# Transposing transfers for tokens and attention output, a paired start, and another order of the last superchunk

**Profile.** One profiled execution on the slowest core, in us unless ns is written; L12 is line 12 of the kernel. 1 busy time (PEld: TensorE's weight loads), 2 busy tenths in 40 slices (PEclk: granted clock), 3 DMA queues, 4 the chain that ended last, 5 costly groups with the idle time before them and its releaser, 6 DMA issues.

```text
span 1050.7 us, 20803 instructions; the slowest of 8 cores (1046.0 to 1050.7 us)
## 1 busy us (share of the span) xinstructions
PE 955.8 (91%) x7392; PEld 639.1 (61%) x7392; DVE 586.5 (56%) x1291; ACT 453.5 (43%) x913; POOL 156.1 (15%) x140
## 2 busy tenths in 40 slices
PE   0746799999999999999999999999999999999985
PEld 0523476767576676767576676757576676757552
DVE  2310665747566465846556465846556465846452
ACT  1221253444545453544545454544545354544522
POOL 2010202021121102021121102011121202011020
PEclk9976899999999999999999999999999999999996
DMA  9999722332231323342231333232231233223131
GB/s 147 177 161 170 110 41 92 61 91 42 69 85 44 83 45 92 54 99 41 67 86 28 90 56 92 46 107 41 61 86 27 92 60 91 42 48 64 22 82 50
DMA packets 67172, 79.86 MB, mean 76 GB/s; under 512 B 44272, under 2 KB 45552, under 8 KB 67072
## 3 DMA queue, kind: packets, MB, share of 16 engines
q0 software_dynamic: 12928, 31.98, 19.6%
q1 hardware_dynamic: 54144, 46.55, 17.2%
HBM read 68.53 MB, written 16.81 MB: 81 GB/s over the span
## 4 chain that ended last, share of the span: by engine, by line
PE 80%; issue 7%; DMA 5%; DVE 3%; ACT 3%; POOL 1%; DVEq 0%; ACTq 0%; SPq 0%; POOLq 0%
PE pD L324 39%; PE pD L312 30%; DMA wvt_sb<-wvt 4%; DVE o_bf L712 2%; ACT L981 2%; PE pT L502 2%; PE pO L486 1%; PE pO L489 1%; PE pT L515 1%; PE pO L446 1%; PE pL L426 1%; PE pO L439 1%; PE pA L473 1%; PE pA L396 1%; DVE wvt_sb L795 1%
## 5 line engine op out<-in xcount | busy, mean ns | idle before, releaser
L324 PE MATMUL pD<-wv_sb,xnT 128*128 128x512 bf16 x512 | 123.6, 386 | 10.4 <-DMA wv_sb<-wv 10.4
L312 PE MATMUL pD<-xk,wkt_sb 128*128 128x256 bf16 x1024 | 121.5, 275 | 6.5 <-DMA wkt_sb<-wkt 6.5
L324 PE MATMUL pD<-wvt_sb,kact 128*128 128x512 bf16 x512 | 120.0, 383 | 7.7 <-DVE wvt_sb L795 7.7
L324 PE MATMUL pD<-wrt_sb,xr 128*128 128x512 bf16 x512 | 115.9, 385 | 9.4 <-DMA wrt_sb<-wrt 9.4
L312 PE MATMUL pD<-xnT,wq_sb 128*128 128x256 bf16 x1024 | 122.9, 275 | 1.2 <-ACT xnT L902 1.2
L312 PE MATMUL pD<-xnT,wk_sb 128*128 128x256 bf16 x1024 | 119.6, 274 | 2.3 <-DMA wk_sb<-wk 2.3
L324 PE MATMUL pD<-wo_sb,oT 128*128 128x512 bf16 x512 | 118.4, 385 | 2.8 <-ACT oT L988 2.8
L312 PEld LDWEIGHTS pD<-xk,wkt_sb 128*128 128x128 bf16 x1024 | 98.9, 99 | 24.7 <-issue 9.8
L312 PEld LDWEIGHTS pD<-xnT,wq_sb 128*128 128x128 bf16 x1024 | 100.1, 98 | 18.9 <-issue 1.5
L263 POOL TENSOR_SCALAR xn_bf<-xb,negm,lnr 128x1024 bf16<-128x1024 f32 x32 | 54.4, 1703 | 380.9 <-ACT lnr L894 380.9
L312 PEld LDWEIGHTS pD<-xnT,wk_sb 128*128 128x128 bf16 x1024 | 100.3, 98 | 16.7 <-issue 2.5
(11 more groups left out here) (102 smaller groups left out, 1281.3 us busy)
## 6 DMA issues: line engine op xcount, KB each, us to landing
xb<-x SPq DMA_DIRECT2D x32, 512.0 KB, 4.3
F<-x POOLq DMA_DIRECT2D x32, 512.0 KB, 5.6
out<-F SPq DMA_DIRECT2D x32, 512.0 KB, 5.4
lbc<-lamrow SPq DMA_DIRECT2D x16, 256.0 KB, 5.0
wq_sb<-wq POOLq DMA_DIRECT2D x1, 2048.0 KB, 24.9
wk_sb<-wk POOLq DMA_DIRECT2D x1, 2048.0 KB, 25.7
wrt_sb<-wrt POOLq DMA_DIRECT2D x1, 2048.0 KB, 42.9
wv_sb<-wv POOLq DMA_DIRECT2D x1, 2048.0 KB, 41.7
```

The costliest lines, as they stand in the source:

```text
L312: m = e.matmul(out=bank[:, t2 * 256:(t2 + 1) * 256], lhsT=wt[:, d * 1024 + (2 * g + t2) * 128:d * 1024 + (2 * g + t2) * 128 + 128], rhs=sr ...
L324: m = e.matmul(out=bank[:], lhsT=src(d), rhs=wt[:, d * 1024 + h2 * 512:d * 1024 + h2 * 512 + 512], start=(d == 0), stop=(d == 7))
```

**Timings so far.**

| what | value |
|---|---|
| median time | 1049.55 us |
| time of the profiled execution | 1052.24 us |
| its span (slowest core) | 1050.7 us |
| TensorE matmuls, busy | 955.8 us (91%) |
| VectorE, ScalarE, GpSimd, busy | 586.5, 453.5, 156.1 us |
| granted TensorE clock, 75 to 100 us | 0.64 |
| granted TensorE clock, 172 to 234 us | 1.00 |
| PE busy, 26 to 100 us | 42.7 of 74 us |
| PE busy, 1000 to 1051 us | 34.0 of 51 us |
| kT<-k_sb, transposing transfer, x16, median to landing | 4.4 us |
| F<-x, x added by transfer, x32, median to landing | 5.6 us |
| out<-F, store, x32, median to landing | 5.4 us |

**Computes.**

```python
xn = (x - mean(x)) / sqrt(var(x) + 1e-5)
q, k, v = silu(xn @ Wq), silu(xn @ Wk), xn @ Wv            # 4 heads of 256
f = log_sigmoid(xn @ Wf) / 8;  s = 1 - exp(f)              # 4 heads of 64 slots
# for each token t:
hk = hk * exp(f) + k[:, None] * s;  p = softmax(q / 16 @ hk)
hv = hv * exp(f)[:, None] + s[:, None] * v;  o = p @ hv
attn = (o * rsqrt(mean(o * o) + 1e-5) * g_norm_w) @ Wo     # mean per head
xr = mu_r * xn + (1 - mu_r) * xn_prev                      # xn_prev: the token before
xk = mu_k * xn + (1 - mu_k) * xn_prev
ffn = sigmoid(xr @ W_r.T) * (relu(xk @ W_k.T) ** 2 @ W_v.T)
out = x + attn + ffn
```

**Patch.** Three things change.

1. From superchunk 2 on the normalised tokens, and for all superchunks the attention output, are transposed by transfers of SyncE's queue (xnT and oT get two buffers); TensorE's transposes and ScalarE's copies of them go. The wo blocks stand later in a superchunk, between the kf blocks.
2. Superchunks 0 and 1 run side by side: each weight is used for both before the next one is needed. wq and wvt are loaded by column halves, chunks 2 and 3 of x early, and wo right behind wvt; the gates of superchunk 1 have a bank of their own. The keys of superchunk 0 are transposed on TensorE. Buffers that are still idle hold the second set.
3. In the last superchunk q, k, v and kf come first, then the attention of both chunks with the wo of superchunk 14, then r, vf and the last wo. The output's scaling is split by chunk there.

The diff, cut to its core:

```diff
 # dense blocks
-    order = []
-    for s in range(ns):
...
+    order = [("q", g) for g in (0, 1, 4, 5, 2, 3, 6, 7)]
+    for kind in ("k", "r"):
+        order += [(kind, g) for g in range(8)]
+    order += [("v", g) for g in range(7)]
+    order += [("kf", g) for g in range(4)]
+    order += [("v", 7)]
+    order += [("vf", g) for g in range(4)]
+    order += [("kf", 4 + g) for g in range(4)]
+    order += [("wo", g) for g in range(4)]
+    order += [("vf", 4 + g) for g in range(4)]
 # SyncE
+            def tokens_by_feature(c):
+                s, j = c // 2, c % 2
+                w.wait_ge(S["g_xn"], c + 1)
+                w.wait_ge(S["t_v"], 4 * (s - 1))
+                w.wait_ge(S["t_f"], s - 1)
+                w.wait_ge(S["v_mixk"], 9 * (s - 1))
+                e.dma_start_transpose(out=xnT3[s % 2][:, :, 16 + j * 128:144 + j * 128],
+                                      in_=xn_bf[:, j * 1024:(j + 1) * 1024]).then_inc(S["d_xT%d" % j], 16)
+
+            def out_by_feature(c):
+                j = c % 2
+                w.wait_ge(S["v_osc"], 4 * c + 4)
+                w.wait_ge(S["t_wo"], 2 * (c - 1))
...
+                e.dma_start_transpose(out=oT[j][:].rearrange("p (i t) -> p i t", i=8), in_=o_bf[j][:]
+                                      ).then_inc(S["d_oT%d" % j], 16)
...
-            for s in range(NS):
+            last_gates(0)
+            load_x(4)
+            load_x(5)
+            for s in range(1, NS):
                 keys_by_token(s)
-                if s + 2 < NS:
-                    load_x(s + 2)
+                out_by_feature(2 * s - 2)
+                out_by_feature(2 * s - 1)
+                if s < NS - 1:
+                    tokens_by_feature(2 * s + 2)
+                    tokens_by_feature(2 * s + 3)
...
                 last_gates(s)
-                if s > 0:
-                    store(2 * s - 2)
-                    store(2 * s - 1)
+                store(2 * s - 2)
+                store(2 * s - 1)
 # GpSimd
-            load_w("wq")
+            load_half("wq", 0)
+            load_half("wq", 1)
             normalize(0)
-            for nm in ("wk", "wrt", "wf", "wv", "wkt", "wvt"):
+            load_w("wk")
+            normalize(1)
+            for nm in ("wrt", "wf", "wv", "wkt"):
                 load_w(nm)
+            load_half("wvt", 0)
+            load_half("wvt", 1)
+            load_w("wo")
 # TensorE, superchunks 0 and 1 from the gates on
+            gates(0)
+            scores(0)
+            gates(1)
+            for g in range(4):
+                v(0, g)
+            decays(0)
+            scores(1)
+            for g in range(3):
+                v(1, g)
+            slots_by_slot(0)
+            kf(0, 0)
+            kf(0, 1)
+            logits(0)
+            updates(0)
...
+            v(1, 3)
+            vf(0, 0)
...
+            decays(1)
+            updates(1)
+            weights_by_slot(1)
+            kf(1, 0)
+            token_weights(1)
+            scores(2)
+            kf(1, 1)
+            read_out(1)
...
+            wo(0, 0)
+            wo(0, 1)
+            weights_by_slot(2)
+            wo(1, 0)
+            wo(1, 1)
+            vf(1, 0)
...
 # TensorE, the middle superchunks
                 v(s, 0)
-                if old:
-                    out_by_feature(c0 - 2)
                 v(s, 1)
-                if old:
-                    wo(c0 - 2, 0)
-                    wo(c0 - 2, 1)
-                    out_by_feature(c0 - 1)
+                v(s, 2)
                 decays(s)
-                v(s, 2)
                 scores(c1)
-                if old:
-                    wo(c0 - 1, 0)
-                    wo(c0 - 1, 1)
                 kf(s, 0)
+                wo(c0 - 2, 0)
+                wo(c0 - 2, 1)
                 slots_by_slot(s)
                 kf(s, 1)
+                wo(c0 - 1, 0)
+                wo(c0 - 1, 1)
                 logits(c0)
 # TensorE, the last superchunk from the kf blocks on
+            kf(s, 2)
+            weights_by_slot(c0)
+            kf(s, 3)
+            token_weights(c0)
+            wo(c0 - 2, 0)
+            wo(c0 - 2, 1)
+            read_out(c0)
+            logits(c1)
+            wo(c0 - 1, 0)
+            wo(c0 - 1, 1)
+            weights_by_slot(c1)
+            r(s, 0)
+            token_weights(c1)
+            r(s, 1)
+            read_out(c1)
+            r(s, 2)
+            r(s, 3)
+            for g in range(4):
+                vf(s, g)
+            for c in (c0, c1):
                 wo(c, 0)
                 wo(c, 1)
 # VectorE
-            def halve_wvt():
-                w.wait_ge(S["d_wvt"], 16)
-                for n in range(4):
...
+            def halve_wvt(h2):
+                w.wait_ge(S["d_wvt%d" % h2], 16)
+                for n in (0, 1):
```

More of the change, by code:

```diff
@@ L191, in build_program, with q_cols, k_cols, r_cols @@
         PLACE = {kg: n for n, kg in enumerate(ORDER)}
+        COUNT = {kg: sum(1 for o in ORDER[:n + 1] if o[0] == kg[0]) for n, kg in enumerate(ORDER)}
+        q_first = F_sb[1][:].bitcast(BF16)
+        t_e1 = o_bf[1][:].bitcast(F32)
+        def q_cols(s, a, n):
+            return q_buf[:, a:a + n] if s else q_first[:, a:a + n]
+        def k_cols(s, a, n):
+            return k_buf[:, a:a + n] if s else oT[a // 1024][:, a % 1024:a % 1024 + n]
+        def r_cols(s, g):
+            return t_r[:, g * 512:g * 512 + 512] if s else xb[g // 2][:, g % 2 * 512:g % 2 * 512 + 512]
+        def x_of(c):
+            if c // 2 == 1:
+                return t_r[:, c % 2 * 1024:c % 2 * 1024 + 1024]
+            return F_sb[c % 2][:] if c // 2 == 2 else xb[c % 2][:]
+        def wait_x(w, s, j):
+            if s == 1:
+                w.wait_ge(S["d_y%d" % j], 16)
+            else:
+                w.wait_ge(S["d_x%d" % j], 16 * max(s, 1))
+        def F_of(c):
+            return F_sb[c % 2] if c > 1 else xb[c]
+        def gate_of(s):
+            return t_e1 if s == 1 else t_e[:]
+        def v_of(s):
+            return v_sb if s else xn_bf
+        def xr_of(s):
+            return kact if s == 1 else xr
+        def xk_of(s):
+            return xr if s == 1 else xk
+        def rms_before(s):
+            return s + (s > 0)
         def bank_of(kind, i):
@@ L517, in tokens_by_feature, with first_keys @@
                                     identity=identb[:])
                 m.then_inc(S["t_xT"], 1)
[L520 to L523, removed]
+            def first_keys(n):
+                w.wait_ge(S["s_k"], 2 * n + 2)
+                w.wait_ge(S["s_xT"], 4 + n)
+                for i in range(8):
+                    m = e.transpose(out=pT[:, i * 128:(i + 1) * 128],
+                                    in_=k_cols(0, n * 1024 + i * 128, 128), identity=identb[:])
+                m.then_inc(S["t_xT"], 1)
@@ new lines, in _ @@
+            first_tokens(0)
+            first_tokens(1)
+            q(0, 0)
+            q(0, 1)
+            first_tokens(2)
+            first_tokens(3)
+            q(1, 0)
+            q(1, 1)
+            for s in (0, 1):
+                q(s, 2)
+                q(s, 3)
+            for g in range(4):
+                k(0, g)
+            first_keys(0)
+            k(1, 0)
+            first_keys(1)
+            for g in (1, 2, 3):
+                k(1, g)
+            for s in (0, 1):
+                for g in range(4):
+                    r(s, g)
@@ new lines, in _ @@
+            gates(0)
+            scores(0)
+            gates(1)
+            for g in range(4):
+                v(0, g)
[8 more added lines that the diff above has]
+            updates(0)
+            kf(0, 2)
+            kf(0, 3)
+            weights_by_slot(0)
+            v(1, 3)
+            vf(0, 0)
+            token_weights(0)
+            vf(0, 1)
@@ L524, in _ @@
+            wo(1, 0)
+            wo(1, 1)
+            vf(1, 0)
+            token_weights(2)
+            vf(1, 1)
+            read_out(2)
+            logits(3)
+            vf(1, 2)
+            vf(1, 3)
+            for s in range(2, NS - 1):
+                c0, c1 = 2 * s, 2 * s + 1
                 q(s, 0)
-                if old:
-                    updates(c0 - 1)
-                    weights_by_slot(c0 - 1)
+                updates(c0 - 1)
+                weights_by_slot(c0 - 1)
                 q(s, 1)
@@ L575, in _ @@
                 vf(s, 3)
-            last = 2 * NS - 1
-            updates(last)
-            weights_by_slot(last)
-            token_weights(last)
-            read_out(last)
-            for c in (last - 1, last):
-                out_by_feature(c)
+            s, c0, c1 = NS - 1, NCH - 2, NCH - 1
+            q(s, 0)
+            updates(c0 - 1)
+            weights_by_slot(c0 - 1)
+            q(s, 1)
+            q(s, 2)
+            token_weights(c0 - 1)
+            q(s, 3)
+            k(s, 0)
+            read_out(c0 - 1)
+            for g in (1, 2, 3):
+                k(s, g)
+            gates(s)
+            scores(c0)
```

(252 more changed lines are left out.)

454 lines of the change are left out of this document (247 added, 207 removed).

**After the run.** Change in run time: -8.0%.

The changed kernel takes 966.29 us (median of 4 runs, 964.65 to 966.61) against 1049.66 us: the ratio is 0.920, 95% interval 0.9185 to 0.9217. That is 83.4 us less. The profiled executions took 1052.24 us before and 964.65 us after, 87.6 us apart, so terms read from the two traces add up to some 4 us more than the medians differ by.

The account below looks back on a forecast made before the run. The prediction took TensorE to bound the middle of the kernel. It summed 1049.55 - 35 (middle) - 22 (start) - 14 (end) = 978 us and said 977 us, range 962 to 996.

Parts of the forecast that it names:

- all three mechanisms: Middle: transposes to hidden transfers, 35 us; start: superchunk 1's work in stream gaps, 22 us; end: attention ahead, 14 us.
- 2.7 us from each superchunk: Middle: transposing transfers and later wo remove transposes and waits in thirteen superchunks, about 2.7 us each, 35 us together.
- The strongest way to the other side: Transposing transfers land late on their shared queue; 6 us waiting in each of 14 superchunks, about 1062 us; slower: chance 0.03.
- 30 us for superchunk 1's blocks in the gaps of the weight stream: Start: TensorE does superchunk 1's q, k, r and v (16 blocks, 28 us) in gaps; with the gates about 30 us.
- 2 us for halving wvt in two parts: Start: doing the halving of wvt by halves adds 2 us of gain.
- 10 us back in waits: Start: four chunks of attention share little dense work, so about 10 us are taken back, leaving 22 us.
- The bytes ahead of it stay about the same: Start: the bytes loaded ahead of wvt, which ends the weight stream at 111.4 us, stay about the same.
- 14 us: End: with attention ahead, 31 us behind the last ffn block become about 14; less 3 us of waits, 14 gained.
- 3 us of new waits: End: 3 us of new waits are subtracted from the gain, leaving 14 us.
- The path named for the 14 us: End: behind the last ffn block, one residual add by transfer (5.6 us), two additions and a store, about 14 us.

**Why the prediction was right, and where its terms were off.**

**The measured outcome and its main cause.** The kernel went from 1049.66 to 966.29 us because TensorE, which paces it, lost work and waits in three stretches that follow each other: 32.5 us at the start, 35.9 us in thirteen middle superchunks, 19.3 us at the end, by the two traces. By the medians the start is worth about 28 us, since the traces differ by 4 us more than the medians and the start is where executions and cores vary. The forecast was 977 us, with 962 to 996 as the range; the direction and all three mechanisms held, and the gain of 83 us was put at 73. The missing 10 us are at the start and the end, both taken too small.

**Middle: right to 1 us.** The forecast took 2.7 us from each superchunk, 1.8 us of transposes and 0.9 us of waiting for the normalised output; it fell from 59.40 to 56.64 us, by 2.76. Both parts were shown alone. Four groups of eight unused transposes put back on TensorE made a superchunk 1.52 us longer and the kernel 18.8 us slower (964.61 to 983.4 us). Moving only the places of v and wo in the kernel before, with the keys by a plain transfer in both, made a superchunk 1.13 us shorter and the kernel 15 us faster (1047.07 to 1032 us). 1.52 and 1.13 leave 0.1 us of the 2.76. Each part was off by 0.2 to 0.3 us, one up and one down, so that the sum fits to 0.1 us is in part luck. ScalarE lost 50 us of work in the middle (366.74 to 316.77 us), but that isn't the gain: with its copies still gone the unused transposes brought the time back.

**The strongest way to the other side did not come about.** It was that the transposing transfers land late on their crowded queue, which would have given 1062 us. They landed after 3.2 us (median, at most 6.0) for the attention output, TensorE waited for them three times, at the start and the end, for 9.5 us, and plain transfers in their place gave 964.61 us, under 2 us less. The Trainium skill's DMA: Bandwidth & Descriptors, in its rules for kernel authors, advises to issue a transfer early and wait for it late, so that its fixed cost overlaps with work. The trace agrees: no wait for one lies between 156 and 892 us.

**Start: the step that was off is a size.** The forecast credited 30 us for superchunk 1's blocks in the gaps of the weight stream, 2 us for halving wvt in two parts, and took 10 us back in waits. The blocks less the waits came out nearly right: from the end of superchunk 0's ffn to superchunk 2 it took 59.3 us before (129.13 to 188.45) and 40.95 us after (115.00 to 155.95), 18.4 us less, against 20. The waits in that stretch were 9.0 us (4.80, 2.86 and 1.37). With q, k and v of superchunk 1 put back behind that ffn the kernel lost 16.3 us. One cost in this stretch the forecast didn't name: the granted clock was 0.70 between 130 and 147 us, behind the first of these waits, and two pairs of wo blocks took 6.50 and 5.19 us, where such a pair takes 3.62 us at the full clock later:

```profile
132.83 6.50 PE L439 MATMUL pD<-wo_sb,oT 128*128 128x512 bf16 x16 [4.80 <-DMA oT<-o_bf]
...
188.71 3.62 PE L439 MATMUL pD<-wo_sb,oT 128*128 128x512 bf16 x16
```

That is 4.4 us. TensorE's busy time in the stretch fell from 58.4 to 31.9 us with this cost in it, so some 31 us of work left it, against 30, and its idle time grew from 0.9 to 9.1 us, by 8.2 against 10. The misses nearly cancel, so that 18.4 lies so close to 20 is in part luck.

The 2 us was the mis-sized term: by the traces superchunk 0's ffn ended 14.1 us sooner (about 10 us, if the 4 us by which the traces overstate the start all belong here). It has three parts. wvt landed 7.1 us sooner (111.42 to 104.29 us). From landing to the first block that waits for all of it, it took 6.9 us before (to 118.36) and 1.65 us after (to 105.94), 5.3 us less. And one block of 1.7 us was done ahead of that. The forecast had also taken 116.2 us, the end of the first of four slices of the halving, for the start of ffn's second product, which came at 118.36 us.

**Why the first two of these were missed.** "The bytes ahead of it stay about the same" was the wrong test. In the kernel before, the transposing transfer of the keys, issued at 50.1 us into the stream, landed after 31.4 us. A plain one in its place brought wvt some 5 us sooner between two traces and the time to 1047.07 us, 2.7 us less. The change transposes those keys on TensorE and so cleared the stream; that this is most of the 7.1 us wasn't shown in the changed kernel itself. The other part is mainly a collision. GpSimd could square kact only behind the issue of wo's load, which waited for the gate row until 110.7 us; so its four squares met VectorE's halving. VectorE's and GpSimd's timelines before:

```profile
111.51 6.49 DVE L795 TENSOR_SCALAR wvt_sb<-wvt_sb 128x2048 bf16<-128x2048 bf16 x4 [2.34 <-DMA wvt_sb<-wvt]
...
111.61 4.02 POOL L271 TENSOR_TENSOR kact<-krelu 128x512 bf16<-128x512 bf16 x4
```

and after, where the squares ran from 93.22 to 100.5 us:

```profile
104.39 1.29 DVE L1039 TENSOR_SCALAR wvt_sb<-wvt_sb 128x2048 bf16<-128x2048 bf16 x2 [4.98 <-DMA wvt_sb<-wvt]
```

The first of the four slices took 4.68 us before, until just behind the last square, and the others about 0.68 us each. So of the 5.3 us some 4.0 are the collision, and 1.3 the two slices fewer that the halves leave to do. The Trainium skill's SBUF — State Buffer, in the section on who interferes with whom, says that VectorE in its two-port modes and GpSimd contend for one port pair, that the one that issues first has it for the whole instruction, and that the other blocks outright. The trace agrees that one blocks: 4.68 us beside the squares, 0.68 without. It doesn't show the order: VectorE's record starts 0.10 us ahead of GpSimd's, and yet it was VectorE that took longer.

**End: also a size.** The forecast gave 14 us: the 31 us behind the last ffn block becoming 14, less 3 us of new waits in the attention ahead of it. Behind that block it took 16.2 us (946.82 to 963.0), with 1.9 us of waiting for the last transposed output. The new waits ahead did not appear, and superchunk 15 itself lost its transposes and waits too, which the forecast left out by counting thirteen superchunks. 19.3 us came. With the last superchunk's order alone put back the end took 16.1 us longer and the kernel 979.49 us, which leaves about 3 us of the 19.3 to the transfers and the later wo.

The path named for the 14 us was the last residual add by transfer, two additions and a store. The chain that ended last ran instead through the last chunk's scaling, its transposing transfer (5.67 us) and the last wo blocks; the residual add was a close second, since the last addition waited only 0.25 us for TensorE. The old end had also cost the clock: between 1025 and 1036 us, where TensorE was busy for 3.7 us of 11, the granted clock was 0.50, and the first of the last two pairs of wo blocks took 6.29 us:

```profile
1035.15 6.29 PE pD L324 x16
...
1043.30 3.63 PE pD L324 x16
```

After, both pairs took 3.6 us, at a granted clock of 1.00. So some 2.7 us of the gain at the end are clock, which the forecast didn't price.

**What stays open.** At the start, the runs show the 12 blocks (16.3 us) and the keys' transfer (2.7 us in the kernel before); the r blocks, the early gates, the column halves and the squares ahead of the halving weren't taken apart, and their shares of the rest are read from the two traces only.

**What to carry to other kernels.**

Where one engine paces a stretch (here TensorE, busy for 98% of the middle), the operations taken from it and the waits in front of it can be counted and added, here right to 0.1 us per superchunk; put them back one by one to see that they are two things. At a start paced by a load stream, ask two things of it: which work can use a weight that has landed, and what beside the bytes rides in the stream or falls on the moment of landing. A chain of small steps behind the last dense block is cured by moving the chain ahead of dense work that doesn't depend on it; what remained here was one residual add and one transposed output, side by side, and one store. Look at the granted clock wherever TensorE has waited: here blocks behind a wait took up to 1.8 times as long. And see how far one trace stands from the median: here two traces overstated a gain by 4 us.

**What the runs showed of the hardware that was not expected.**

The one transposing transfer that was issued in the weight stream was dear, the others were cheap: 128 by 2048 bf16 landed after 4.4 us (median) in the kernel before, but after 31.4 us at 50.1 us, between the weight loads, and its issue then took 14.4 us on SyncE's queue against 1.6. A bf16 scaling on VectorE of 0.68 us took 4.68 us when four squares of GpSimd started 0.1 us behind it. And the old end shows what a bare chain of small steps costs beside its own length: between 1025 and 1036 us TensorE was busy for 3.7 us, its granted clock was 0.50, the lower of its two levels, and the next pair of wo blocks took 6.29 us instead of 3.63.
